# Swin-style attention over image strips: the five engines' orders, the PSUM banks and y's statistics are made anew

## The chip, the cores and the metric

The kernel runs on one NeuronCore of a Trainium2 chip, in one launch. The metric is the device time in microseconds (us) of that launch. Five engines have instruction streams of their own and meet through semaphores: TensorE (PE; its weight loads are shown as PEld), VectorE (DVE), ScalarE (ACT), GpSimd (POOL) and SyncE (SP), which here issues the DMA transfers.

## The reference

The input x has 32 images of 112 x 112 pixels and 96 channels, in float32. Two layers follow each other:

```
x = x + window_attention(group_norm(x))      # windows 7x7, shifted by 3, 3 heads of 32
x = x + (conv5x5_depthwise(g) * alpha + bias) * g + g,   g = group_norm(x)
```

The group norm has 32 groups of three channels and takes mean and variance over a whole image. In the attention each window's 49 tokens give queries, keys and values (96 channels each), scores with a relative position bias and, at the image's edges, a mask, a softmax, the weighted values and a projection. The second group norm needs the statistics of y, the first layer's result, over a whole image.

## The kernel before

The work has two stages. In the first (the attention, "phase_b") an image is cut into 16 vertical strips of 7 columns; a strip holds 16 windows of 49 tokens. 512 strips, numbered t = 16 n + j, go through one after the other. In the second ("phase_c") the depthwise convolution is done as banded products, and its loops are not touched by the diff.

Each engine has a program written out by hand. A helper, `walk`, calls an engine's `step(n, j, ...)` for every strip: within an image the first strips and the last two are written out, and those between them are a loop over two strips; around that is a loop over the images 1 to 29. So the order of the lines in `step` is the order of that engine's work, and semaphores alone tie the engines together.

For a strip t the steps are: PE forms queries (L766) and keys (L774) from the normalised tokens xn, ACT and DVE copy them from PSUM (L476, L656, L664), PE multiplies them to scores in three groups of 6, 6 and 4 windows (L781), DVE adds bias and mask (L644) and takes the row maximum (L651), POOL subtracts it (L421), ACT takes the exponential (L488). PE transposes the result p (L800), ACT copies it to pt (L495), PE multiplies it with the values (L811; v from L791), DVE divides by the sums (L679, L681) to o_norm, PE transposes that (L818), ACT copies it to oT (L482), PE projects (L826), and DVE adds x from xres to form the strip y_strip (L673). SP stores y_strip to y_patch in DRAM and loads xres and xin of later strips.

While image n is worked on, PE transposes the strips of image n + 1 (xin, L751), ACT and DVE copy them to xT (L458, L569), and DVE takes their statistics (L575). PE also transposes each y_strip (L751 again) for y's statistics on DVE (L582). At strip 14 the statistics of both are put together: L592 and L595 aggregate, PE averages over groups (L833, L837), POOL takes the power (L427), and the next image's normalisation (L468) can begin. The results for y are spread to rows (L843, L538) and written to DRAM for the second stage.

There are eight PSUM banks. Scores have three of them, shared with the queries; banks 3 and 4 serve keys, values and the transposes of xin and y_strip, 5 and 6 the p transposes, and 7 the weighted values, o's transposes and part of the projection. A semaphore such as qk_done or y_done counts several operations of a kind, and a wait names a count, for instance

```
pe.wait_ge(q_evac, 2 * t + 1)
pe.wait_ge(k_evac_act, 4 * t + 3)
```

Of the kernel before, what the change touches and what calls it, by code (L numbers as in the profile page):

```python
# [14 lines left out]
F32 = mybir.dt.float32  # L15
# [57 lines left out]
def attention_then_conv(nc, x, qkv_w, qkv_b, proj_w, proj_b, bias_win, taps, alpha, bias, masks, eye, group, out):  # L73
# [7 lines left out]
    with ctx:  # L81
# [6 lines left out]
        ps_scores = ctx.enter_context(nc.psum_tensor("ps_scores", [128, NCH, 512], F32))  # L88
        bank3 = ctx.enter_context(nc.psum_tensor("bank34", [128, 2, 512], F32))
        bank5 = ctx.enter_context(nc.psum_tensor("bank56", [128, 2, 512], F32))  # L90
        bank7 = ctx.enter_context(nc.psum_tensor("bank7", [128, 512], F32))

        def q_bank(i):
            return ps_scores[:, 1 + i, :]

        def bk(b):
            return bank3[:, b - 3, :] if b < 5 else bank5[:, b - 5, :] if b < 7 else bank7[:, :]

        ident = sb("ident", [128, 128])
        small = sb("small", [128, 16])  # L100
        alpha_col, gate_one = small[:, 0:1], small[:, 1:2]
# [7 lines left out]
        xT_done, xT_evac_act, xT_evac_dve, x_stats = sem("xT_done"), sem("xT_evac_act"), sem("xT_evac_dve"), sem("x_stats")  # L109
        xn_done, qk_done, q_evac, k_evac_act, k_evac_dve = (  # L110
            sem("xn_done"), sem("qk_done"), sem("q_evac"), sem("k_evac_act"), sem("k_evac_dve"))
        v_done, v_evac_act, v_evac_dve = sem("v_done"), sem("v_evac_act"), sem("v_evac_dve")
        scores_done, bias_added, max_done, sub_done, exp_done = (
            sem("scores_done"), sem("bias_added"), sem("max_done"), sem("sub_done"), sem("exp_done"))
        pt_done, pt_evac, av_done, recip_done, on_done = (
            sem("pt_done"), sem("pt_evac"), sem("av_done"), sem("recip_done"), sem("on_done"))
        ot_done, ot_evac, proj_done, y_done, yT_done, y_stats = (
            sem("ot_done"), sem("ot_evac"), sem("proj_done"), sem("y_done"), sem("yT_done"), sem("y_stats"))
# [12 lines left out]
        with phase_b:  # L131
# [15 lines left out]
            v_sb = sbb("v_sb", [128, NG, 2, NH, 2, HV])  # L147
# [3 lines left out]
            pt = sbb("pt", [128, NG // 2, NH, 2, TOK])  # L151
# [15 lines left out]
            y_bn = sbb("y_bn", [C, NW, 2, 6])  # L167
            y_agg_in = sbb("y_agg_in", [C, NW, 2, 6])
# [8 lines left out]
            rows_sb = sbb("rows_sb", [128, ROWS])  # L177
# [18 lines left out]
            ACT_KEYS, DVE_KEYS = (0, 1), (2,)  # L196
            QK0 = C + HD

            def key_block(i, h):

                if h == 0:
                    rows_, b, column = slice(C, QK0), q_bank(i), 0
                else:
                    low = (PAD if i else 0) + HD * (h - 1)
                    rows_, b, column = slice(low, low + HD), bk(3 + i), 1
# [8 lines left out]
            def walk(eng, step):  # L214
                def image(n, prev, ahead, last_ahead):
# [3 lines left out]
                    with eng.Fori(first // 2, NW // 2 - 1) as k:  # L219
                        for u in range(2):  # L220
                            step(n, 2 * k + u, u, True, ahead)
                    step(n, NW - 2, 0, True, ahead)
# [7 lines left out]

            def xT_half(slot, b):

                w0, w1 = ((0, 4), (4, WS))[b]
                return (bk(3 + b)[0:C, 0:H * (w1 - w0)].rearrange("c (w i h) -> c w i h", i=NW, h=WS),
                        xT[:, bass.ds(slot, 1), :, w0:w1, :].rearrange("c a i w h -> c w (a i) h"))

            def v_halves(o):
                rows_ = slice(PAD * o, PAD * o + TOK)
                return (v_sb[rows_, :, :, :, o, 0:HD].rearrange("k (m g) a h d -> k m (g a h) d", m=2),
                        bank3[rows_, :, 0:HP * C].rearrange("k m (g d) -> k m g d", d=HD))  # L240
# [8 lines left out]
            def _(sp):  # L249
# [50 lines left out]
                def stage(n, q, prev, ahead, group=0):  # L300
# [3 lines left out]
                    if prev:  # L304
                        sp.wait_ge(y_done, 2 * t)
                    load(xres, n, j, xres_loaded)
                    if ahead:
                        sp.wait_ge(xT_done, 2 * (t + NW + 2))
# [35 lines left out]
                with sp.Fori(1, NW // 3) as k:  # L344
                    for u in range(3):
                        sp.wait_ge(xT_done, 2 * (3 * k + u - 2))
                        load(first_in[u], 0, 3 * k + u, first_loaded[u])
                sp.wait_ge(xT_done, 2 * (NW - 3))
                load(first_in[0], 0, NW - 1, first_loaded[0])
                sp.wait_ge(xT_done, 2 * (NW - 2))  # L350
                load(first_in[1], 1, 0, first_loaded[1])
                sp.wait_ge(xT_done, 2 * (NW + 1))
# [21 lines left out]
                sp.wait_ge(y_done, 2 * NI * NW)  # L374
# [7 lines left out]
            def _(pool):  # L382
# [4 lines left out]
                nc.gpsimd.memset(v_sb[:, :, :, :, :, :], 0.0).then_inc(setup_pool, 1)  # L387
                nc.gpsimd.memset(k_sb[:, :, :, :], 0.0).then_inc(setup_pool, 1)
                nc.gpsimd.memset(p_sb[:, :, :, :], 0.0).then_inc(setup_pool, 1)
                nc.gpsimd.memset(y_bn[:, :, :, :], 1.0).then_inc(setup_pool, 1)  # L390
                nc.gpsimd.memset(y_agg_in[:, :, :, :], 1.0).then_inc(setup_pool, 1)
                nc.gpsimd.memset(minus_half[:, :], -0.5).then_inc(setup_pool, 1)

                pool.wait_ge(setup_pool, 8)
                nc.gpsimd.memset(oT[C:C + 1, :, :, :], 1.0).then_inc(setup_pool, 1)

                for o, lo in enumerate((0, PAD)):
                    pool.wait_ge(setup_pool, 9 + o)
                    nc.gpsimd.memset(v_sb[lo:lo + PAD, :, :, :, o, HD:HV], 1.0).then_inc(setup_pool, 1)
# [18 lines left out]
                def subtract(t, i):  # L418
                    p0, p1 = CHUNKS[i]
                    pool.wait_ge(max_done, NCH * t + i + 1)  # L420
                    nc.gpsimd.tensor_tensor(t_sb[0:PAIRP, p0:p1], t_sb[0:PAIRP, p0:p1],  # L421
                                            mx[0:PAIRP, p0:p1].unsqueeze(3).broadcast_to([PAIRP, p1 - p0, NH, TOK]),
                                            ALU.subtract).then_inc(sub_done, 1)
# [6 lines left out]

                def step(n, j, u, prev, ahead):
# [3 lines left out]
                    if isinstance(j, int) and j == NW - 2:  # L435
                        power(n + 1)

# [740 lines left out]
```

## Time and profile before

| | |
|---|---|
| median of 3 runs | 9094.64 us (9085.6 to 9102.5) |
| profiled execution | 9090.02 us, span 9088.2 us |
| mean granted clock of TensorE | 0.947 of full speed |
| busy in the span: PE, PEld | 8003.4 us (88%), 6686.6 us (74%) |
| busy in the span: DVE, ACT, POOL | 6782.4 us (75%), 5807.5 us (64%), 2286.5 us (25%) |

The busy shares are averages over both stages. The ends of matmuls are modelled, so it is the distance from one start to the next that tells how long a group holds PE.

### The profile page before, as it was taken

What the parts mean: (1) busy time and instruction counts of PE and PEld (TensorE: products, weight loads), DVE (VectorE), ACT (ScalarE), POOL (GpSimd) and SP (SyncE); (2) the same over time, 40 slices, a digit from 0 to 9 for tenths busy, and PEclk for the clock granted to TensorE, in tenths of its full rate; (3) what the DMA queues carried; (4) which work ended last, traced back from release to release, by engine and by line L of the source; (5) the groups of instructions that cost most, each with busy time, mean ns of one, the idle gap of its engine ahead of it and who ended that gap; (6) DMA issues with size and microseconds to landing.
All of it is one profiled execution on the core that took longest, in us unless ns stands there. A gap on an engine that the chain in (4) does not pass through costs nothing. (4 is left out here: it accounts for less than half of the span.)

```text
span 9088.2 us, 324141 instructions
## 1 busy us (share of the span) xinstructions
PE 8003.4 (88%) x118096; PEld 6686.6 (74%) x118096; DVE 6782.4 (75%) x12770; ACT 5807.5 (64%) x10803; POOL 2286.5 (25%) x2136
## 2 busy tenths in 40 slices
PE   7999999999999999999999999999999477777776
PEld 6777777777777777777777777777777366666665
DVE  7888888888888888888888888888887344444443
ACT  5666665656666666666666666666665577777776
POOL 2211111111111111111111111111121254444444
PEclk9999999999999999999999999999999788888888
DMA  3222222222222222222222222222221688888887
GB/s 126 76 73 72 72 73 69 72 70 72 70 73 72 72 73 73 71 73 73 71 72 72 71 73 73 71 71 73 72 77 50 168 177 180 178 177 184 183 180 154
DMA packets 1097220, 875.26 MB, mean 96 GB/s; under 512 B 958885, under 2 KB 981976, under 8 KB 1091844
## 3 DMA queue, kind: packets, MB, share of 16 engines
q1 hardware_dynamic: 1092868, 850.63, 38.7%
q8 instruction: 569, 9.32, 0.5%
q0 software_dynamic: 3584, 13.69, 0.4%
q14 instruction: 199, 1.63, 0.1%
HBM read 509.56 MB, written 355.49 MB: 95 GB/s over the span
## 5 line engine op out<-in xcount | busy, mean ns | idle before, releaser
L421 POOL TENSOR_TENSOR t_sb<-t_sb,mx 113x441 f32<-113x441 f32 (+1 forms) x1536 | 1276.6, 845 | 5323.4 <-DVE mx L651 5323.4
L1075 PE MATMUL bank<-z,band 128*64 128x112 f32 x24576 | 1423.0, 273 | 573.1 <-ACT z L1052 439.9
L488 ACT ACTIVATE p_sb<-t_sb 113x441 f32<-113x441 f32 (+1 forms) x1536 | 818.5, 533 | 1619.6 <-POOL t_sb L421 1562.0
L1075 PEld LDWEIGHTS bank<-z,band 128*64 128x64 f32 x24576 | 1284.8, 145 | 711.4 <-ACT z L1052 563.8
L1052 ACT ACTIVATE z<-y_img,rows 128x116 f32<-128x116 f32 x3072 | 1484.0, 581 | 450.0 <-DMA y_img<-y_patch 381.3
L781 PE MATMUL ps_scores<-k_sb,q_sb 96*49 96x147 f32 x16384 | 1300.3, 302 | 125.7 <-issue 110.0
L1105 DVE SCALAR_TENSOR_TENSOR gated_z<-bank,small,z 128x464 f32<-128x464 f32 x768 | 538.4, 701 | 1144.0 <-PE bank L1075 1136.9
L1084 POOL TENSOR_TENSOR y_img<-gated_z,y_img 128x464 f32<-128x464 f32 x512 | 955.1, 1891 | 1024.0 <-DVE gated_z L1105 1023.9
L781 PEld LDWEIGHTS ps_scores<-k_sb,q_sb 96*49 96x49 f32 x16384 | 1021.1, 129 | 229.0 <-issue 223.6
L811 PEld LDWEIGHTS bank<-v_sb,pt 113*49 113x49 f32 x24576 | 895.7, 128 | 205.3 <-issue 111.5
L644 DVE TENSOR_TENSOR t_sb<-ps_scores,bias_sb 113x441 f32<-113x441 f32 (+1 forms) x1536 | 854.7, 556 | 191.3 <-PE ps_scores L781 184.7
L800 PE MATMUL bank<-ident,p_sb 113*113 113x113 f32 x6144 | 975.3, 282 | 9.8 <-DVE y_strip L673 9.8
L811 PE MATMUL bank<-v_sb,pt 113*49 113x66 f32 x24576 | 926.1, 226 | 0.8 <-ACT oT L482 0.7
L651 DVE TENSOR_REDUCE mx<-t_sb 113x9 f32<-113x441 f32 (+1 forms) x1536 | 863.0, 562 | 52.9
L482 ACT ACTIVATE oT<-bank 96x392 f32<-96x392 f32 x1024 | 528.9, 517 | 481.1 <-PE bank L818 479.7
L800 PEld LDWEIGHTS bank<-ident,p_sb 113*113 113x113 f32 x6144 | 728.7, 178 | 116.5 <-issue 12.6
L791 PE MATMUL bank<-w_qkv,xn 96*49 96x96 f32 x16384 | 782.8, 248 | 0.0
L766 PE MATMUL ps_scores<-xn,w_qkv 96*128 96x392 f32 x2048 | 767.4, 496 | 0.6 <-ACT xn L468 0.6
L791 PEld LDWEIGHTS bank<-w_qkv,xn 96*49 96x49 f32 x16384 | 680.0, 124 | 80.7 <-issue 80.6
L495 ACT ACTIVATE pt<-bank 113x588 f32<-113x588 f32 x1024 | 665.2, 650 | 108.7 <-PE bank L800 98.0
L664 DVE TENSOR_SCALAR k_sb<-bank,b_keys 32x392 f32<-32x392 f32 x1024 | 641.0, 626 | 105.1 <-PE bank L774 87.6
L656 DVE TENSOR_SCALAR q_sb<-ps_scores,small 96x392 f32<-96x392 f32 x1024 | 636.7, 622 | 96.1 <-PE ps_scores L766 67.9
(78 smaller groups left out, 11080.1 us busy)
## 6 DMA issues: line engine op xcount, KB each, us to landing
y_img<-y_patch SPq DMA_DIRECT2D x128, 1392.0 KB, 22.9
out<-y_img SPq DMA_DIRECT2D x512, 294.0 KB
xres<-in_x SPq DMA_DIRECT2D x485, 252.0 KB
xin<-in_x SPq DMA_DIRECT2D x470, 252.0 KB
y_patch<-y_strip SPq DMA_DIRECT2D x1152, 70.9 KB
y_patch<-y_strip SPq DMA_DIRECT2D x384, 73.5 KB
y_patch<-y_strip SPq DMA_DIRECT2D x288, 60.8 KB
xres<-in_x SPq DMA_DIRECT2D x485, 34.1 KB
```

The source lines that it names most:

```text
L421: nc.gpsimd.tensor_tensor(t_sb[0:PAIRP, p0:p1], t_sb[0:PAIRP, p0:p1], mx[0:PAIRP, p0:p1].unsqueeze(3).broadcast_to([PAIRP, p1 - p0, NH, TOK]),
L488: nc.scalar.activation(p_sb[0:PAIRP, :, p0:p1, 0:TOK].rearrange("q h p k -> q p h k"), t_sb[0:PAIRP, p0:p1], ACT.Exp).then_inc(exp_done, 1)
L644: nc.vector.tensor_tensor(t_sb[0:PAIRP, p0:p1].rearrange("q p h k -> q (p h k)"), ps_scores[0:PAIRP, i, 0:NH * TOK * (p1 - p0)], bias_sb[0 ...
L651: nc.vector.tensor_reduce(mx[0:PAIRP, p0:p1], t_sb[0:PAIRP, p0:p1], AX_X, ALU.max).then_inc(max_done, 1)
L766: nc.tensor.matmul(q_bank(i)[0:QK0, 0:HS], w_qkv[:, 0:QK0], xn[:, NP * i:NP * i + NP, 0:TOK], start=True, stop=True).then_inc(qk_done, 1)
L781: mm = nc.tensor.matmul(ps_scores[PAD * a:PAD * a + TOK, i, at:at + NH * TOK], q_sb[:, TOK * w:TOK * w + TOK], k_sb[:, w, :, :].rearrange( ...
L791: mm = nc.tensor.matmul(bank3[PAD * o:PAD * o + TOK, g // 2, at:at + C], xn[:, 4 * g + 2 * o + a, 0:TOK], w_qkv[:, 2 * C:3 * C], start=Tru ...
L800: mm = nc.tensor.transpose(bk(b)[0:PAIRP, at:at + PAIRP], p_sb[0:PAIRP, h, pair:pair + 2, :].rearrange("q o k -> q (o k)")[:, 0:PAIRP], id ...
L811: mm = nc.tensor.matmul(av[PAD * a:PAD * a + TOK, 2 * g:2 * g + 2, h, :], pt[0:PAIRP, g, h, a, :], v_sb[0:PAIRP, NG // 2 * m + g, a, h, :, ...
L1052: zz = nc.scalar.activation(z[g % 3][:, i, :], img[:, c, :], ACT.Identity, bias=rows[u][:, 2, c:c + 1], scale=rows[u][:, 1, c:c + 1])
L1075: mm = nc.tensor.matmul(conv_bank(g)[rows_, BLK * i + b0:BLK * i + b0 + OUTB], band[:, block, CG * g + i, rows_], z[g % 3][:, i, NWB * blo ...
L1084: engine.tensor_tensor(part, v[g % 3][:, :, :], part, ALU.add).then_inc(done, 1)
```

## The change

The steps stay the same; where they stand, which bank they use and how they are signalled changes.

- `step` of PE, DVE and ACT is written in another order. In strip t's step PE now does the second p transposes, the weighted values, o's transposes and the projection of t - 1, two score groups and the first p transposes of t, and the keys, queries, values and first score group of t + 1.
- The banks are given anew to suit that, and v_sb and pt have two buffers each.
- Each kind of operation, and each half or third of it, has a semaphore of its own that counts strips (`after(eng, signal, t, ago)`), and a step waits for every operation that it depends on, also for those that read a buffer before it is written anew.
- y's statistics are not taken from transposes. POOL subtracts a row of pivots (the mean of x, and a constant of the projection) from y_strip, squares the difference and adds both to sums, in four operations of 112 x 672. PE adds the sums over pixels once per image with 14 small products, DVE forms mean and variance from them.
- The last strip of the next image is transposed once more ahead of its place, so that its statistics can be taken from PSUM.
- The loop over two strips has one pair of strips less in it, and two more strips are written out at an image's end.

The core of the diff:

```
-            ACT_KEYS, DVE_KEYS = (0, 1), (2,)
+            B_PT, B_AV, B_OT, B_V = (2, 6), (2, 6), (4, 4), 6
+            B_SCORES, B_Q, B_K, B_X, B_PROJ = (1, 5, 3), (3, 5), 0, (1, 0), (4, 5)
...
+            def after(eng, signal, t, ago=0):
+                count = t - ago + 1
+                if not (isinstance(count, int) and count < 1):
+                    eng.wait_ge(signal, count)
...
-                    with eng.Fori(first // 2, NW // 2 - 1) as k:
+                    with eng.Fori(first // 2, NW // 2 - 2) as k:
...
+                        nc.gpsimd.tensor_tensor(y_dev[:, 0], strip, row, ALU.subtract).then_inc(y_summed, 1)
+                        pool.wait_ge(y_summed, 4 * t + 1)
+                        nc.gpsimd.tensor_tensor(y_dev[:, 1], y_dev[:, 0], y_dev[:, 0], ALU.mult).then_inc(y_summed, 1)
+                        nc.gpsimd.tensor_tensor(y_acc[:, 0], y_acc[:, 0], y_dev[:, 0], ALU.add).then_inc(y_summed, 1)
...
                 def step(n, j, u, prev, ahead):
...
+                    row_max(t, 0)
+                    if prev:
+                        normalise_out(t - 1, 0)
+                    add_bias(t, 2, kind_of(j))
...
+                    if prev:
+                        residual(t - 1, 1 - u, *before(n, j))
...
+                    if ahead:
+                        move_xT(t + NW + 1, ahead_of(n, j)[1], t + 2)
+                    if more:
+                        add_bias(t + 1, 0, 0 if last else kind_of(j + 1 if isinstance(j, int) else j))
...
                 def scores(t, i, xT_used=None):
+                    for half in range(2):
+                        after(pe, q_evac[half], t)
+                        for h in range(NH):
+                            after(pe, k_evac[h][half], t)
...
-                    if prev:
-                        transposes(y_strip[1 - u], yT_done)
```

First place: PE, one strip. Before, from the p transposes of a strip to its values; "x12" counts equal products, and y_strip's transposes stand between p's and o's.

```order
L800 MATMUL bank<-ident,p_sb 113x113 x3
L766 MATMUL ps_scores<-xn,w_qkv 128x392 x2
L774 MATMUL bank<-xn,w_qkv 64x392 x2
L811 MATMUL bank<-v_sb,pt 49x2x33 x12
L800 MATMUL bank<-ident,p_sb 113x113 x6
L751 MATMUL bank<-ident,y_strip 96x112 x7
L818 MATMUL bank<-ident,o_norm 96x113 x4
L781 MATMUL ps_scores<-k_sb,q_sb 49x147 x6
L811 MATMUL bank<-v_sb,pt 49x2x33 x12
L781 MATMUL ps_scores<-k_sb,q_sb 49x147 x10
L818 MATMUL bank<-ident,o_norm 96x113 x4
L791 MATMUL bank<-w_qkv,xn 49x96 x16
```

In the changed kernel PE has this from the first score group of a strip on (psum is the one tensor of all banks; L936 scores, L973 p transposes, L987 weighted values, L918 keys, L999 o's transposes, L908 queries).

```order
L936 MATMUL psum<-k_sb,q_sb 49x147 x6
L973 MATMUL psum<-ident,p_sb 113x113 x6
L987 MATMUL psum<-v_sb,pt 49x2x33 x12
L936 MATMUL psum<-k_sb,q_sb 49x147 x4
L226 REGISTER_ALU
L918 MATMUL psum<-xn,w_qkv 64x392 x2
L936 MATMUL psum<-k_sb,q_sb 49x147 x6
L987 MATMUL psum<-v_sb,pt 49x2x33 x12
L999 MATMUL psum<-ident,o_norm 96x113 x4
L908 MATMUL psum<-xn,w_qkv 128x392 x2
L999 MATMUL psum<-ident,o_norm 96x113 x4
```

The y_strip row is gone, and score groups, weighted values, keys and queries of three strips stand between o's transposes and what they need.

Second place: POOL, two strips at an image's end. Before, it has the three subtractions of each strip (the first two are one row) and, at strip 14, the power.

```order
L421 TENSOR_TENSOR t_sb<-t_sb,mx 113x441 x2
L421 TENSOR_TENSOR t_sb<-t_sb,mx 113x294
L427 TENSOR_TENSOR stat<-var_eps,minus_half 96x2
L416 DMA band_dram<-in_taps 5x28x96 x5
L421 TENSOR_TENSOR t_sb<-t_sb,mx 113x441 x2
L421 TENSOR_TENSOR t_sb<-t_sb,mx 113x294
```

In the changed kernel, at the same place:

```order
L456 TENSOR_TENSOR t_sb<-t_sb,mx 113x441 x2
L456 TENSOR_TENSOR t_sb<-t_sb,mx 113x294
L462 TENSOR_TENSOR stat<-var_eps,minus_half 96x2
L488 TENSOR_TENSOR y_dev<-y_strip,pivot_row 112x672
L490 TENSOR_TENSOR y_dev<-y_dev 112x672
L491 TENSOR_TENSOR y_acc<-y_acc,y_dev 112x672
L493 TENSOR_TENSOR y_acc<-y_acc,y_dev 112x672
L451 DMA band_dram<-in_taps 5x28x96 x5
L456 TENSOR_TENSOR t_sb<-t_sb,mx 113x441 x2
L456 TENSOR_TENSOR t_sb<-t_sb,mx 113x294
```

Four operations on the strip before stand between one strip's subtractions and the next one's.

Third place: PE, what it waits for ahead of score groups, in the loop over two strips. Before:

```order
L879 ISA [waits q_evac]
L882 REGISTER_ALU [waits k_evac_dve,k_evac_act]
L781 MATMUL ps_scores<-k_sb,q_sb 49x147 [waits bias_added]
L781 MATMUL ps_scores<-k_sb,q_sb 49x147 x5
L888 REGISTER_ALU [waits pt_evac]
L811 MATMUL bank<-v_sb,pt 49x2x33 [waits ot_evac]
```

In the changed kernel, the group of four windows and the keys behind it:

```order
L936 MATMUL psum<-k_sb,q_sb 49x147 [waits k_evac_head0_1,q_evac1,k_evac_head1_1,k_evac_head2_0,k_evac_head2_1,k_evac_head1_0,pt_evac0,k_evac_head0_0,q_evac0]
L936 MATMUL psum<-k_sb,q_sb 49x147 x3
L913 REGISTER_ALU
L226 REGISTER_ALU [waits xT_evac1]
L918 MATMUL psum<-xn,w_qkv 64x392 [waits xn_done1,xn_done0]
```

Three or four waits ahead of a score group have become nine.

## Rows read from the trace of the kernel before

**Rows 1.** Busy time of the engines in the attention stage (start:end; length, then busy).

```profile
core 0: us, PE busy (x) PEld busy (x) DVE busy (x) ACT busy (x) POOL busy (x), PEclk, DMA share, GB/s
110.00:7058.00 6948.00, 6521.14 (x93026) 5357.03 (x93020) 5916.14 (x11593) 4250.69 (x7660) 1310.68 (x1590) 0.97 0.27 72
```

**Rows 2.** Timeline of PE in steady strips: start us, length us, operation.

```profile
3002.62 0.85 PE L800 MATMUL bank<-ident,p_sb 113*113 113x113 f32 x6
3003.73 0.87 PE L751 MATMUL bank<-ident,y_strip 112*96 112x112 f32 x7 [0.27 <-ACT k_sb L476]
3004.44 0.55 PE L818 MATMUL bank<-ident,o_norm 113*96 113x113 f32 x4
3004.92 0.96 PE L781 MATMUL ps_scores<-k_sb,q_sb 96*49 96x147 f32 x12
3005.71 0.87 PE L811 MATMUL bank<-v_sb,pt 113*49 113x66 f32 x24
3006.41 1.43 PE L781 MATMUL ps_scores<-k_sb,q_sb 96*49 96x147 f32 x20
3008.00 0.60 PE L818 MATMUL bank<-ident,o_norm 113*96 113x113 f32 x4 [0.17 <-DVE o_norm L681]
...
3011.14 0.55 PE L800 MATMUL bank<-ident,p_sb 113*113 113x113 f32 x3
3011.53 0.84 PE L751 MATMUL bank<-ident,xin 112*96 112x112 f32 x7
...
3012.53 1.50 PE L766 MATMUL ps_scores<-xn,w_qkv 96*128 96x392 f32 x4
...
3015.46 0.85 PE L800 MATMUL bank<-ident,p_sb 113*113 113x113 f32 x6
...
3025.53 0.84 PE L766 MATMUL ps_scores<-xn,w_qkv 96*128 96x392 f32 x2
```

**Rows 3.** Timeline of DVE at an image's end: the residual of three strips.

```profile
3101.40 0.92 DVE L673 TENSOR_TENSOR y_strip<-bank,xres 112x384 f32<-112x384 f32 x2
...
3120.02 0.92 DVE L673 TENSOR_TENSOR y_strip<-bank,xres 112x384 f32<-112x384 f32 x2
...
3139.29 0.92 DVE L673 TENSOR_TENSOR y_strip<-bank,xres 112x384 f32<-112x384 f32 x2
```

**Rows 4.** Busy time of the engines in about one steady strip.

```profile
3000.00:3013.00 13.00, 12.57 (x184) 10.31 (x183) 11.48 (x23) 8.48 (x16) 2.50 (x3) 1.00 0.26 70
```

**Rows 5.** Timeline of DVE in a steady strip: the two statistics of y.

```profile
3005.03 1.02 DVE L582 BATCH_NORM_STATS2 y_bn<-bank 96x448 f32 x2
```

**Rows 6.** Groups of POOL by shape: busy us in all, mean ns of one, idle before.

```profile
L1084 POOL TENSOR_TENSOR y_img<-gated_z,y_img 128x464 f32<-128x464 f32 x512 | 955.1, 1891 | 1024.0 <-DVE gated_z L1105 1023.9
L421 POOL TENSOR_TENSOR t_sb<-t_sb,mx 113x441 f32<-113x441 f32 x1024 | 950.4, 928 | 5323.4 <-DVE mx L651 5323.4
L421 POOL TENSOR_TENSOR t_sb<-t_sb,mx 113x294 f32<-113x294 f32 x512 | 346.8, 677 | 0.0
```

**Rows 7.** A wait instruction of PE's sequencer (min/median/max ns); waits of PEld put down to "issue".

```profile
L893 PEldq EVENT_SEMAPHORE  x512: 51/51/51, 81.2 to 7030.9; - x171
...
PEld ps_scores L781 <- issue: 223.6, 512, 4.4
```

**Rows 8.** SP's DMA issues behind an image's end, and the page's transfer with a landing time.

```profile
3140.41 1.29 SPq L279 DMA_DIRECT2D xres<-in_x  x3
3142.01 1.25 SPq L279 DMA_DIRECT2D xin<-in_x  x3
...
3157.69 1.30 SPq L279 DMA_DIRECT2D xres<-in_x  x3
...
y_img<-y_patch SPq DMA_DIRECT2D x128, 1392.0 KB, 22.9
```

**Rows 9.** PE's wait at an image's start; busy time and clock of two stretches there.

```profile
3130.82 1.71 PE L781 MATMUL ps_scores<-k_sb,q_sb 96*49 96x147 f32 x12 [3.57 <-issue]
...
3123.00:3130.00 7.00, 4.25 (x47) 2.72 (x45) 5.42 (x11) 3.81 (x8) 0.00 (x0) 0.95 0.33 84
3130.00:3137.00 7.00, 6.18 (x66) 5.59 (x68) 3.62 (x7) 0.75 (x2) 1.23 (x2) 0.56 0.10 24
```

More of the change, by code:

```diff
@@ L770, in keys @@
                     for i in range(2):
[L771 to L778 removed]
+                        low = PAD * i
@@ new lines, in keys, with scores @@
+                        nc.tensor.matmul(bk(B_K)[low:low + C - HD, 0:HS], w_qkv[:, QK0:2 * C], xn[:, NP * i:NP * i + NP, 0:TOK],
+                                         start=True, stop=True).then_inc(k_done[i], 1)
+                def scores(t, i, xT_used=None):
+                    p0, p1 = CHUNKS[i]
+                    for half in range(2):
+                        after(pe, q_evac[half], t)
+                        for h in range(NH):
+                            after(pe, k_evac[h][half], t)
+                    if i == 0:
+                        if xT_used is not None:
+                            pe.wait_ge(xT_evac[0], xT_used)
+                    elif i == 1:
+                        after(pe, y_done[1], t, 2)
+                    else:
+                        after(pe, pt_evac[0], t, 1)
@@ L786, in values @@
-                def values():
+                    mm.then_inc(scores_done[i], 1)
+                def values(t):
+                    for i in range(2):
+                        after(pe, xn_done[i], t)
+                    after(pe, on_done[1], t, 2)
+                    after(pe, pt_evac[1], t, 2)
                     for g in range(NG):
@@ new lines, in step @@
+                        weighted_values(t - 1, 1 - u, 0)
+                    scores(t, 2)
+                    if more:
+                        keys(t + 1, transposed)
+                    scores(t, 1)
+                    if prev:
+                        weighted_values(t - 1, 1 - u, 1)
+                    if end_near and ahead:
+                        transpose_x_last(*ahead_of(n, j), t)
+                    if prev:
+                        transpose_o(t - 1, 0)
+                    if more:
+                        for i in range(2):
+                            queries(t + 1, i)
@@ L916, in step @@
+                    if prev:
+                        transpose_o(t - 1, 1)
+                    if second:
+                        after(pe, bias_added[0], t)
+                        y_sums(n - 1)
                     if last:
+                        after(pe, on_done[0], t, 1)
+                        if more:
+                            pivot_form(n + 1)
                         row_forms(n + 1)
                     if more:
-                        queries(t + 1)
-                        keys(s if ahead else None)
@@ new lines, in step @@
+                    if ahead:
+                        transpose_x(*ahead_of(n, j), t, 1)
+                    if second and not ahead:
+                        pe.wait_ge(y_moments_done, 5 * n - 4)
+                    if more:
+                        scores(t + 1, 0, transposed + 1 if ahead else transposed)
+                walk(pe, step)
+                t = NI * NW - 1
+                transpose_p(t, 1, more=False)
+                weighted_values(t, 1, 0)
+                weighted_values(t, 1, 1)
@@ L950, in _ @@
+                transpose_o(t, 0)
+                transpose_o(t, 1)
+                project(t, 0, False)
+                project(t, 1, False)
+                for half in range(2):
+                    after(pe, y_done[half], t)
+                after(pe, on_done[0], t)
+                y_sums(NI - 1)
+                pe.wait_ge(y_moments_done, 5 * NI)
                 pe.wait_ge(rows_evac, NI)
```

725 lines of the change are left out of this document (421 added, 304 removed).

## The prediction

> **What bounds the kernel now.** I read the profile by stages first. The attention stage (110 to 7058 us) holds TensorE busy for 6521 of 6948 us, VectorE for 5916, ScalarE for 4251 and GpSimd for 1311 [rows 1]. The convolution behind it takes the rest of the span, 9088 - 7058 = 2030 us. The diff leaves the convolution's loops alone, and the load of the first image ahead of 110 us apart from small setup, so both stay as they are.
>
> Next I read PE's timeline over one steady strip. From one set of six p transposes to the next it is 12.84 us (3002.62 to 3015.46), and between the queries of the next strip 13.00 (3012.53 to 3025.53); 12.92 on average, so 512 strips make 6615 us [rows 2]. What makes up the rest is the image ends, read from the residual's starts: there two strips last 18.62 and 19.27 us, 12.1 us more than two plain ones, 31 times [rows 3]. Within a strip PE is close to its own pace, which the starts show, since a start tells how long the group before held PE. The six p transposes at 3002.62 hold it 1.11 us, though three of that size take 0.39, hence six 0.78: 0.33 us is a wait for the keys' copies, of which the row itself names 0.27. The twenty score passes at 3006.41 hold it 1.59 us where twelve take 0.79, hence twenty 1.32: 0.27 us is a wait for o_norm. So 0.60 us of this strip is waiting and 12.24 is PE at its own pace. VectorE comes second, with 11.48 us in 13.0; ScalarE has 8.48 and GpSimd 2.50 [rows 4].
>
> **The change part by part.**
>
> *y's statistics.* The seven transposes of y_strip leave PE: 3003.73 to 3004.44, 0.71 us a strip. Two y statistics leave VectorE: 1.02 us [rows 5]. PE's own pace is then 12.24 - 0.71 = 11.53 us, and VectorE's sum 11.48 - 1.02 = 10.46. Per image there come back 14 small products, a pivot product, five small VectorE operations and seven extra transposes for the next image's last strip; with 0.71 us for seven transposes this is 1 to 2 us an image, which I count with the image ends.
>
> *y's sums on GpSimd.* Each strip gains four tensor operations on 112x672, behind the three subtractions. No such shape runs before. Nearest row: the subtraction, 928 ns at 441 elements and 677 at 294, hence 1.71 ns an element and 928 + 231 x 1.71 = 1.32 us at 672. Far row: the convolution's strided add, 1.89 us at 464 elements, hence 2.74 us [rows 6]. The new operands lie side by side like the subtraction's, so I take 1.35 us, with 1.32 and 2.74 as ends. GpSimd then has 2.53 + 5.4 = 7.9 us a strip (ends 7.8 and 13.5), hidden under PE at the near end and the bound at the far one.
> The Trainium skill speaks against this part: "GPSIMD Engine Reference", section 4.1, puts elementwise work on VectorE and calls GpSimd about two times slower on two inputs. Its section 3.1 gives 4497 ns for 2048 elements; an estimate from that is 1.48 us for 672, by which GpSimd would have 8.4 us a strip and the sum would stay the same.
> The sums also queue ahead of the next strip's subtractions. They start at y's residual, which in the new order has two VectorE operations behind it in its pass, about 1.0 us at 11.48/23 each [rows 4]. So they end 4 x 1.35 + 0.3 (an allowance for three waits) - 1.0 = 4.7 us into the next strip, and the subtractions at 7.2. The p transposes that need the first exponentials stand in PE's last quarter, from about 9 us on. That leaves 1 to 2 us; 0.5 us more per operation uses it up.
>
> *The order.* Strip t's scores now alternate with the weighted values of t-1 and the keys and queries of t+1, as the order pieces show. Both waits found above should end, because what PE waited for is issued earlier: o_norm has score groups and keys of other strips ahead of it, and the key copies have the values and the projection behind them. What is late next is the chain that goes round with the strip on ScalarE: key copies, oT copies, exponentials, xT, v and pt copies, normalisation. Its whole sum is 8.48 us against 11.5, so there is room, and 1.0 us on VectorE (11.53 - 10.46). Cover gone, each late microsecond would cost 512 us in all.
>
> *One signal per operation.* The loop's two strips on PE hold 56 semaphore waits before and 140 after, and 31 instructions a strip that only wait, where there were 3. One takes 51 ns on PE's sequencer [rows 7], so 28 more take 1.43 us. Below: nothing, since the sequencer runs ahead while matmuls queue; the score group at 3006.41 starts with no idle time put down to it though three waits precede it. Above: all 1.43. For the weight loads of the first score group the profile does name "issue", 223.6 us in 512 [rows 7]; less 31 jumps of 3.57 us (below) that is 113 us, 0.2 each. I take 0.1 us a strip, nearer to nothing, because PE itself idled little of it: 11.63 us a strip. Gain: (12.92 - 11.63) x 512 = 660 us.
>
> *The transfers.* Their number stays, but SyncE's queue gets less time. Behind an image end it needs 17.3 us for one strip (3140.41 to 3157.69: twelve pieces of y and the borders) [rows 8]. At 11.63 a strip this leaves it 5.7 us behind. The xin load is issued 1.6 us behind xres's start; its landing is in no row of its own, and lies between the 1.25 us of its issues and, scaled from 22.9 us for 1392 KB to 294 KB, 4.8; I take 3. By my count of groups PE reads it 2.5 us ahead of the residual's place, 9 us after the residual that releases it. So it comes 5.7 + 1.6 + 3 - 9 = 1.3 us late once, and about 1 us at the next strip of twelve pieces: 2.3 us an image, + 70 us. Ends: nothing, and 6 us an image, + 185.
>
> *Image ends.* Of the 12.1 us, 3.57 is PE idle at the jump back to the image loop, with no engine named. Behind it the mean clock of 7 us is 0.56, mostly at 1.2 of 2.4 GHz, after 7 us in which PE was busy 4.25 [rows 9]; that costs about 3 us, and the other long strip has such a stretch too. The new end has one aggregation on VectorE instead of two and takes the last strip's statistics earlier, but the jump stays, and the loop body grows from six written strips to eight. I take 11 us: - 30 us; ends 7 and 16.
>
> Sum, against the profiled execution's own 9090.0 us (its span is 9088.2; the median of the runs shown is 9094.6, 0.05% away): 9090 - 660 + 70 - 30 = 8470 us.
>
> **The rivals.**
> A. *The signals eat the gain.* All exposed: 11.53 + 1.43 = 12.96 us a strip, 9090 to 9110 with the image ends as they are; half exposed, 12.25 us and 8750. For it: up to nine waits ahead of each score group. Against: the sequencer was seen ahead of PE.
> B. *GpSimd becomes the bound, and the kernel slower.* At 2.74 us an operation it has 13.5 us, 13.6 with some waiting: 9090 + 0.68 x 512 = 9440. It decides from (12.92 - 2.53)/4 = 2.6 us an operation on; between 1.9 and 2.6 it takes part of the gain. Against: the operands have no stride, and the subtraction, made beside a busy VectorE, stays at 928 ns.
> C. *Better than the sum.* No exposed signals, no late loads, other small waits gone, image ends at 8 us: 11.4 us a strip, 9090 - 778 - 127 = 8190.
> D. *The image ends grow.* VectorE's and ScalarE's image loops grow too, to 401 and 366 instructions, and may wait at the jump as PE does. In series with PE's that is twice 3.57 us more, 222 us: 8690. The Trainium skill's "Runtime: NRT & Kernel Launch", section Instruction fetch mechanics, has a rule for it: a taken branch to a page that is not held forces a fetch. The 3.57 us of PE agree in kind; no row here shows it on the other two.
>
> **How the numbers follow.** The sum as it stands, with strips of 11.4 to 11.9 us (8350 to 8610): 0.52. A, 12.0 to 12.9 us: 0.17, of which 0.02 lies within 0.2%. B, 0.09, and 0.02 for other ways to be slower. C: 0.12. D: 0.08. A measurement of this kernel tells about 0.2% from no change. So faster 0.87, same 0.02, slower 0.11. The range 8200 to 8950 takes in most of C, D and A, and leaves out B.
>
> **What would show it.** Right: no transposes of y_strip on PE and no y statistics on VectorE; four 112x672 rows on GpSimd near 1.35 us; queries 11.6 us apart; convolution 2030 us. Wrong in a step: idle PE put down to "issue" ahead of score groups (A); exponentials that wait for subtractions held behind y_acc (B); xin transposes that wait for a DMA behind an image end; two long strips at image ends above 38 us in sum (D). The forecast is wrong as a whole if steady strips are not below 12.3 us.

## The result, and the profile after

The changed kernel takes 8712.78 us (median of 4 runs, 8705.2 to 8720.3) against 9090.12 us: ratio 0.9583, 95% interval 0.9566 to 0.9599. It is 4.2% faster. Its profiled execution took 8720.3 us (span 8718.5), at a mean clock of 0.935.

The steady strip came out close to the forecast (11.63 us). PE in the changed kernel, start, length, operation:

```profile
3011.12 1.50 PE L908 MATMUL psum<-xn,w_qkv 96*128 96x392 f32 x4
...
3014.40 0.59 PE L878 MATMUL psum<-ident,xin 112*96 112x112 f32 x4
...
3016.90 0.45 PE L878 MATMUL psum<-ident,xin 112*96 112x112 f32 x3
3017.28 0.96 PE L936 MATMUL psum<-k_sb,q_sb 96*49 96x147 f32 x12
3018.17 0.85 PE L973 MATMUL psum<-ident,p_sb 113*113 113x113 f32 x6
3018.95 0.90 PE L987 MATMUL psum<-v_sb,pt 113*49 113x66 f32 x24
3019.68 0.67 PE L936 MATMUL psum<-k_sb,q_sb 96*49 96x147 f32 x8
3020.18 0.83 PE L918 MATMUL psum<-xn,w_qkv 96*64 96x392 f32 x4
3020.84 0.92 PE L936 MATMUL psum<-k_sb,q_sb 96*49 96x147 f32 x12
...
3022.82 1.50 PE L908 MATMUL psum<-xn,w_qkv 96*128 96x392 f32 x4
```

The queries of two strips stand 11.70 us apart (3011.12 to 3022.82), where before it was 12.84 and 13.00 [rows 2]. No row names a wait, and the busy time of this stretch says the same, PE 11.70 of 11.70 us; no other engine is near it (compare [rows 4]; GpSimd has less here than the 8.5 us of 3058.07 to 3069.77, as this strip comes behind an image's first, in which the sums are set anew with fewer operations):

```profile
core 0: us, PE busy (x) PEld busy (x) DVE busy (x) ACT busy (x) POOL busy (x), PEclk, DMA share, GB/s
3011.12:3022.82 11.70, 11.70 (x178) 9.56 (x176) 10.11 (x21) 8.35 (x15) 7.29 (x6) 1.00 0.32 84
```

GpSimd's new groups, by shape (count, busy us, mean ns), answer to [rows 6]:

```profile
L493 POOL TENSOR_TENSOR y_acc<-y_acc,y_dev 112x672 f32<-112x672 f32 x480 | 773.8, 1612 | 0.0
L488 POOL TENSOR_TENSOR y_dev<-y_strip,pivot_row 112x672 f32<-112x672 f32 x480 | 772.8, 1610 | 1449.9 <-DVE y_strip L785 1449.9
L491 POOL TENSOR_TENSOR y_acc<-y_acc,y_dev 112x672 f32<-112x672 f32 x480 | 772.6, 1610 | 0.0
L490 POOL TENSOR_TENSOR y_dev<-y_dev 112x672 f32<-112x672 f32 x480 | 627.1, 1306 | 37.6
```

The loss lies at the image ends. I took the start of every residual (the addition of x that forms y_strip; the first of its two halves) and averaged over the images 2 to 29. A plain strip is one away from an image's end. An image is 218.25 us long before and 207.67 after. Without sixteen plain strips (16 x 12.92 and 16 x 11.70) that leaves 11.5 us an image before and 20.5 after. So the strips gave 1.22 x 512 = 625 us, and the image ends took back 9 us in each of these images. From the first residual to the last the stage fell by 365 us (from 6948 to 6584), so the ends took back some 260 us in all; in the last two images, which lack a part of the steps, it was less. The pieces of one such end, on PE (the bracket is idle time and what ended it):

```profile
3149.47 0.92 PE L936 MATMUL psum<-k_sb,q_sb 96*49 96x147 f32 x12
3150.22 0.86 PE L987 MATMUL psum<-v_sb,pt 113*49 113x66 f32 x24
3154.33 0.96 PE L878 MATMUL psum<-ident,xin 112*96 112x112 f32 x7 [3.25 <-DMA xin<-in_x]
3155.08 0.96 PE L999 MATMUL psum<-ident,o_norm 113*96 113x113 f32 x4
3155.83 2.77 PE L908 MATMUL psum<-xn,w_qkv 96*128 96x392 f32 x4
...
3163.52 0.85 PE L973 MATMUL psum<-ident,p_sb 113*113 113x113 f32 x6 [0.85 <-DVE var_eps L711]
...
3180.54 0.82 PE L973 MATMUL psum<-ident,p_sb 113*113 113x113 f32 x6 [2.46 <-issue]
```

First, in the order of time, the seven transposes of the next image's last strip, placed ahead for its statistics, wait 3.25 us for their load, and behind them PE runs at half clock: the queries hold it 2.62 us (3155.83 to the next start at 3158.45) in place of the 1.33 of plain strips. Then 0.85 us for var_eps. Then the jump back to the image loop, 2.46 us without a named engine. VectorE and ScalarE stand there at the same time and as long:

```profile
3181.61 0.61 DVE L754 TENSOR_REDUCE mx<-t_sb 113x9 f32<-113x441 f32 x1 [2.86 <-issue]
```

```profile
3180.38 0.73 ACT L540 ACTIVATE xn<-xT,stat 96x392 f32<-96x392 f32 x1 [2.78 <-issue]
```

One strip later come the products of y's sums. They hold PE 2.39 us, and then it goes on at 1.2 GHz, at a granted clock of 0.50. PE's rows (at the end of the image before), and windows with the granted clock: behind the products, behind the jump and behind the late load (the columns are those of the window above):

```profile
2994.18 2.46 PE L1021 MATMUL psum<-mean_col,y_acc 112*96 112x2 f32 x28
2996.57 1.53 PE L950 MATMUL psum<-w_qkv,xn 96*49 96x96 f32 x32
2998.03 0.98 PE L878 MATMUL psum<-ident,xin 112*96 112x112 f32 x4
2998.94 2.50 PE L1012 MATMUL psum<-w_proj,oT 97*64 97x96 f32 x28
```

```profile
2998.00:3007.00 9.00, 9.00 (x75) 7.39 (x73) 4.35 (x8) 3.66 (x6) 3.46 (x3) 0.50 0.26 74
3183.00:3189.00 6.00, 5.66 (x45) 4.23 (x46) 3.29 (x8) 1.74 (x4) 0.86 (x1) 0.50 0.24 62
3155.00:3158.00 3.00, 3.00 (x11) 2.05 (x9) 1.58 (x3) 1.69 (x3) 0.00 (x0) 0.50 0.28 71
```

Taking each distance between PE's starts in this image (3150 to 3215 us) against the median of the same distance in plain strips gives, in us: late load 3.3, the seven transposes 0.75, half clock behind them 1.6; group statistics with the wait 1.4; rows and pivots 0.9; jump 2.5, half clock behind it 3.7 (0.4 of it a wait for xn); y's products 2.4, half clock behind them 4.7. The sum is 21.2, for the mean of 20.5.

Not every image has all of these pieces: behind the products the granted clock fell in 24 of the first 31 images, behind the jump in 14 of 28. All waits of PE for loads of xin and at the jump are in two rows of the view of waits (sum us, times, longest):

```profile
PE psum L878 <- DMA xin<-in_x: 114.4, 39, 3.5
PE psum L973 <- issue: 73.8, 28, 4.1
```

### The profile page after: what moved, and what is told of

Read it like the earlier page. It is cut to its first block and busy times, and to the rows that moved or that the text cites. A ratio compares the mean times of both kernels' runs of the same rounds, so it can differ in the third digit from the quotient of the medians.

```text
span 8718.5 us, 343377 instructions
## 1 busy us (share of the span) xinstructions
PE 7835.1 (90%) x115691; PEld 6526.6 (75%) x115691; DVE 6170.4 (71%) x11808; ACT 5828.4 (67%) x10835; POOL 5255.3 (60%) x4155
## 5 line engine op out<-in xcount | busy, mean ns | idle before, releaser
L548 ACT ACTIVATE k_sb<-psum,b_keys 32x392 f32<-32x392 f32 x2048 | 1144.3, 581 | 1176.9 <-PE psum L936 1125.7
L1281 PE MATMUL psum<-z,band 128*64 128x112 f32 x24576 | 1409.9, 272 | 562.6 <-ACT z L1258 433.3
L1281 PEld LDWEIGHTS psum<-z,band 128*64 128x64 f32 x24576 | 1274.8, 144 | 697.6 <-ACT z L1258 561.0
L936 PE MATMUL psum<-k_sb,q_sb 96*49 96x147 f32 x16384 | 1360.6, 298 | 2.7 <-issue 2.0
L936 PEld LDWEIGHTS psum<-k_sb,q_sb 96*49 96x49 f32 x16384 | 992.7, 127 | 305.6 <-issue 294.6
L746 DVE TENSOR_TENSOR t_sb<-psum,bias_sb 113x441 f32<-113x441 f32 (+1 forms) x1536 | 855.8, 557 | 231.8 <-PE psum L936 230.1
L973 PE MATMUL psum<-ident,p_sb 113*113 113x113 f32 x6144 | 911.5, 287 | 94.1 <-issue 73.8
L987 PE MATMUL psum<-v_sb,pt 113*49 113x66 f32 x24576 | 932.3, 226 | 0.2 <-ACT pt L572 0.2
L973 PEld LDWEIGHTS psum<-ident,p_sb 113*113 113x113 f32 x6144 | 723.2, 186 | 275.5 <-issue 199.1
L987 PEld LDWEIGHTS psum<-v_sb,pt 113*49 113x49 f32 x24576 | 839.4, 127 | 59.2 <-issue 6.5
L950 PE MATMUL psum<-w_qkv,xn 96*49 96x96 f32 x16384 | 803.7, 252 | 0.0
L908 PE MATMUL psum<-xn,w_qkv 96*128 96x392 f32 x2048 | 802.0, 514 | 0.0
```

Source lines behind the costliest of these rows:

```text
L548: nc.scalar.activation(dst, src, ACT.Identity, bias=shift).then_inc(k_evac[h][i], 1)
L746: nc.vector.tensor_tensor(t_sb[0:PAIRP, p0:p1].rearrange("q p h k -> q (p h k)"), bk(B_SCORES[i])[0:PAIRP, 0:NH * TOK * (p1 - p0)], bias_s ...
L908: nc.tensor.matmul(bk(B_Q[i])[0:QK0, 0:HS], w_qkv[:, 0:QK0], xn[:, NP * i:NP * i + NP, 0:TOK], start=True, stop=True).then_inc(q_done[i], 1)
L936: mm = nc.tensor.matmul(bk(B_SCORES[i])[PAD * a:PAD * a + TOK, at:at + NH * TOK], q_sb[:, TOK * w:TOK * w + TOK], k_sb[:, w, :, :].rearran ...
L950: mm = nc.tensor.matmul(bk(B_V + g // 2)[PAD * o:PAD * o + TOK, at:at + C], xn[:, 4 * g + 2 * o + a, 0:TOK], w_qkv[:, 2 * C:3 * C], start= ...
L973: mm = nc.tensor.transpose(bk(b)[0:PAIRP, at:at + PAIRP], p_sb[0:PAIRP, h, pair:pair + 2, :].rearrange("q o k -> q (o k)")[:, 0:PAIRP], id ...
```

## The experiments

Each was run against the kernel before; the changed kernel's ratio to compare with is 0.9583. The table's columns behind the ratio are worked out from each profiled execution as above, over the images 2 to 29: the distance between the residuals of two strips in us (12>13 is from strip 12 to 13), an image, and the time per image in which the granted clock is 0.50, that is 1.2 GHz. "4>6" are two strips; two plain ones are 23.39. An edit can shift line numbers, so the same operation has another L in some kernels.

```
kernel      median us   ratio [95% interval]       plain  12>13  13>14  14>15  15>0   0>1    4>6   image   1.2 GHz
before      9090.1                             12.92  12.84  18.58  19.21  12.84  12.84  25.84 218.25  13.4
changed     8712.8      0.9583 [0.9566, 0.9599]   11.70  19.20  12.85  16.32  15.14  14.08  24.82 207.67  19.0
wide        8743.4      0.9630 [0.9613, 0.9647]   11.70  19.46  13.24  16.12  14.20  11.65  29.24 209.24  19.4
swapped     8767.1      0.9650 [0.9635, 0.9666]   11.70  19.68  13.45  15.97  14.71  11.27  28.74 209.07  18.3
xin_early   8635.4      0.9503 [0.9487, 0.9520]   11.70  14.42  13.26  17.03  15.90  14.78  24.65 205.32  20.2
two         8675.6      0.9534 [0.9517, 0.9550]   11.70  20.34  13.47  14.26  15.32  14.39  24.17 207.18  21.3
loads       8569.6      0.9417 [0.9391, 0.9444]   11.70  14.51  12.81  16.74  15.68  14.52  23.39 202.87  15.6
loads_wide  8429.5      0.9276 [0.9264, 0.9288]   11.70  14.53  13.34  16.70  14.20  11.60  23.39 198.97   6.5
best        8388.2      0.9225 [0.9213, 0.9237]   11.70  14.41  14.01  14.11  14.18  11.61  23.39 196.92   5.7
fewer       8752.1      0.9613 [0.9596, 0.9630]   11.70  20.12  13.16  16.21  15.42  14.14  24.66 208.94  22.3
more        9184.6      1.0105 [1.0071, 1.0139]   12.83  18.89  14.07  16.67  16.60  15.68  25.62 222.81  22.6
pool_none   8716.7      0.9598 [0.9569, 0.9626]   11.70  19.16  12.69  16.48  15.43  14.96  24.26 208.21  20.6
pool_more1  8757.3      0.9640 [0.9624, 0.9656]   11.70  18.95  12.52  16.61  15.79  14.36  24.55 208.01  19.2
pool_more2  9068.3      0.9976 [0.9964, 0.9989]   12.08  20.03  13.34  18.04  18.71  15.56  24.16 218.20  28.3
```

### The clock behind y's products: wide, swapped

wide:
```
-            mean_col = sbb("mean_col", [H, 2])
+            mean_col = sbb("mean_col", [H, 64])
...
-  matmul(bk(B_Y_SUMS)[0:C, 2 * s:2 * s + 2], y_acc[:, s, w, :], mean_col[:, :], ...)
+  matmul(bk(B_Y_SUMS)[0:C, 64 * s:64 * s + 64], y_acc[:, s, w, :], mean_col[:, :], ...)
```

> Against the changed kernel (8713 us). Edit: the 14 small products of y's sums keep their count and their weights, but multiply with 64 equal columns in place of 2. Theory N (narrow products): the stretch at 1.2 GHz that follows them once per image (10.2 us at half clock, some 4.7 us lost) comes from PE's passing only two columns a pass; with 64 it stays at 2.4 GHz, the 28 passes hold PE about as long as now (2.39 us), and the time falls by 4.7 x 31 = 146 us to about 8570. Rival: the fall of the clock comes from something else (the idle time at the jump one strip earlier, or the mere run of weight loads): the stretch at 1.2 GHz stays and the time stays within 20 us of 8713.

swapped:
```
+  matmul(bk(B_Y_SUMS)[0:C, 0:2 * C] as (s c), mean_col[:, :], y_acc[:, :, w, :], ...)   # mean_col is [H, C]
+  tensor_tensor(y_masked, bk(B_Y_SUMS)[0:C, 0:2 * C], ident[0:C, 0:C] for both s, ALU.mult)
+  tensor_reduce(y_sums_sb[:, 0:4:2], y_masked, AX_X, ALU.add)
```

> Edit: operands of y's sums exchanged: 7 products (14 passes) whose weights are equal values and whose moving part is 192 columns of y_acc; VectorE picks the diagonal with two small operations more per image. Theory N: no stretch at 1.2 GHz behind them, and PE is held about 1.2 us in place of 2.39; 4.7 + 1.2 - up to 0.6 for VectorE's two operations, 31 times: 8550 (8530 to 8575). Rival: only the products' own time goes, the clock still falls: 8675 to 8713.

The mechanism of theory N showed, the time did not. In wide the products take as long, and the 9 us behind them are at full clock:

```profile
3035.05 2.52 PE L1021 MATMUL psum<-mean_col,y_acc 112*96 112x64 f32 x28
```

```profile
3037.50:3046.50 9.00, 9.00 (x153) 7.72 (x154) 7.40 (x18) 4.05 (x8) 3.80 (x3) 1.00 0.23 56
```

The clock fell behind the products in none of the first 31 images, in place of 24. The strips 15>0 and 0>1 get 3.4 us shorter together. But the strips 4 and 5 get 4.4 us longer, so the kernel is no faster (8743 us). There PE now waits for loads, 2.2 us an image in place of 0.6, and the clock falls behind that wait: the time at 1.2 GHz went from 7.6 us to nothing at 15>0 and 0>1, and from 1.7 to 7.8 at 4>6. The row of all such waits:

```profile
PE psum L878 <- DMA xin<-in_x: 161.3, 67, 3.4
```

67 waits in place of 39. swapped does the same at 0>1 and 4>6; its 14 passes of 192 columns hold PE 2.37 us, so they save no time of their own, and that part of its expectation was wrong. In both the jump stands where it stood, so it is not what made the clock fall behind the products. What is full is SP's queue. SP in wide, behind an image's end (SPq is SP's sequencer):

```profile
3036.27 3.90 SPq L316 DMA_DIRECT2D y_patch<-y_strip  x4
...
3041.85 0.36 SPq L355 DMA_DIRECT2D rows_dram<-rows_sb  x1
3042.41 0.79 SPq L359 DMA_DIRECT2D y_patch<-rows_sb  x2
3043.38 1.16 SPq L364 DMA_DIRECT2D y_patch<-rows_sb  x3
3044.86 1.37 SPq L303 DMA_DIRECT2D xres<-in_x  x3
...
3056.56 1.32 SPq L303 DMA_DIRECT2D xres<-in_x  x3
...
3068.54 1.32 SPq L303 DMA_DIRECT2D xres<-in_x  x3
...
3078.51 1.17 SPq L364 DMA_DIRECT2D y_patch<-rows_sb  x3
```

The loads of xres follow each other at 11.7 and 12.0 us with issues packed between them: the backlog of the first strip is not worked off when the next twelve pieces come at strip 4. Over the strips 0 to 4 of an image SP stands at no wait of 0.3 us or more in wide; in the changed kernel, whose strips behind the products are longer, it stands at waits for 1.0 us there.

### The queue of SP: xin_early, loads, loads_wide

xin_early: of the twelve store pieces of strip 11, six are issued one stage later, behind the loads, and there xin goes first.
```
+  if ahead and j == NW - 3:
+      wait xT_done; load(xin, n + 1, j + 2, xin_loaded)
+      wait y_done;  load(xres, n, j, xres_loaded)
+      store(n, j - 2, parts=slice(1, 2)); store(n, j - 1)
-  store(n, j - 1)
+  store(n, j - 1, parts=slice(0, 1) if ahead and j == NW - 4 else slice(None))
```

> Edit: at an image's end SP holds back half of the twelve store pieces of strip 11 and issues the load of the next image's last strip first. Theory L (late load): PE's wait of 3.3 us ahead of the extra transposes of that strip and the 1.2 GHz stretch behind it (1.6 us) come from the load being issued behind twelve store pieces and xres; both go, 4.9 x 31 = 152 us, to about 8560. Rival: the wait moves: the statistics' chain behind it (group means, spreads, the wait for var_eps) or the residual that waits for the later xres and stores takes the time up, 8650 to 8713; the clock falls at another wait.

The wait of 3.3 us went (12>13 from 19.20 to 14.42 us; PE's waits for xin from 114 us to 26), but of the expected 152 us only 77 were seen: each of 13>14, 14>15, 15>0 and 0>1 became 0.4 to 0.8 us longer, and the time at 1.2 GHz did not fall (20.2 us an image). At 12>13 it went from 5.2 us to nothing, and from 14>15 to 0>1 it grew from 10.9 to 16.7. Both accounts were half right.

```profile
PE psum L888 <- DMA xin<-in_x: 26.3, 22, 2.9
```

loads: xin_early, and the border rows are stored at other strips.
```
+ROWS_AT = (6, 7, 10, 11)
-  if group == 0 and q < PR: save_rows(n - 1, q)
+  if j in ROWS_AT: save_rows(n - 1, ROWS_AT.index(j))
...
-  with sp.Fori(1, NW // 4 - 1) as group:     # SP's loop over groups of four strips
+  for group in range(1, NW // 4 - 1):        # is written out
```

> Edit: xin_early, and SP stores the border rows of the image before at strips 6, 7, 10 and 11 in place of strips 0 to 3; the narrow products stay. Theory S (SP's queue): the widened products gained no time because SP's queue is full from strip 0 to strip 4 of an image (12 pieces, then 6 pieces and border rows four times, then 12 pieces), so the load for strip 4 comes late as soon as PE is not slowed by its clock. Here the late loads at strips 4 and 5 (1.4 us an image in the changed kernel) go as well: 8635 - 43 = 8590. Rival: the late loads at strips 4 and 5 come from the DMA transfers' own time, not SP's order: they stay, 8635, or come at strips 6 to 8 instead.

> Edit: loads and wide together. Theory S with N: PE waits for no load at strips 4 and 5 and the clock does not fall behind the products, so what the wide products gave at strips 0 and 1 (3.4 us an image) is kept: 8590 - 3.4 x 31 = 8485. Rival: the chain takes it up elsewhere again (clock falls behind another wait, or another queue is full): 8560 to 8600.

Strips 4 and 5 are plain ones in both (23.39), and PE's waits for xin are down to 12 us. SP stands at waits for 11 us over the strips 0 to 3 in loads. The transfers are the same ones, so theory S holds: it was the order of SP's issues, not the transfers' time. That SP's loop is written out as well was not run by itself; in wide and xin_early SP has no idle time above 0.3 us at strips 3 to 10 other than at waits, so the loop's jump there is too short to make up the late loads.

```profile
PE psum L889 <- DMA xin<-in_x: 12.3, 21, 0.9
```

With the queue free, the wide products bring what they did not bring alone: 8569.6 to 8429.5 us. 15>0 and 0>1 get 4.4 us shorter, which makes 136 us in 31 images, and the strips 4 and 5 stay plain. The same edit gives 140 us here and nothing where SP is full. (There its median is 31 us longer, but kernels with equal strips differ by as much, see fewer and pool_more1.)

### The jump: two

```
-  with eng.Fori(1, NI - 2) as n:
-      image(n, True, True, True)
+  with eng.Fori(0, (NI - 4) // 2) as m:
+      image(2 * m + 1, True, True, True)
+      image(2 * m + 2, True, True, True)
+  image(NI - 3, True, True, True)
...                                           # SP's image loop likewise
```

> Edit: the image loop's body holds two images, so 13 jumps back are taken in place of 28. Theory J (jump): the idle 2.5 us of PE, VectorE and ScalarE at strip 15 and the 1.2 GHz stretch behind it (3.7 us) belong to the taken jump; 15 of them go, 15 x 6.2 = 93 us, to about 8620, and the images without a jump show neither. Rival: the stall belongs to the straight code of an image's end, which is fetched anew in any case, jump or not: 8700 to 8720.

```profile
PE psum L977 <- issue: 33.8, 13, 2.9
```

13 stalls in place of 28, in the images 2, 4 and so on to 26, so the stall belongs to the taken jump. Straight code shows none: in images without a jump 14>15 is 11.7 us, a plain strip. Of the 93 us only 37 are seen. The 6.2 us a jump were read from one image in which the clock fell; it falls behind half of the jumps, and on average a jump's 14>15 is 16.32 - 11.70 = 4.6 us above a plain strip. Then 14>15 is 2.1 us shorter on average, but 12>13 is 1.1 longer and the time at 1.2 GHz grew to 21.3 us: a part of the price was paid elsewhere. The Trainium skill's "Runtime: NRT & Kernel Launch", section Instruction fetch mechanics, has the rule that a taken branch to a page not held forces a fetch; the count of stalls, which halves with the jumps, agrees. That the stall is such a fetch, no run shows.

### All together: best

> Edit: loads_wide, two images in the loop body of PE, VectorE, ScalarE and GpSimd, and PE without the 20 waits a strip that earlier waits of its own imply. If the parts add up: 8485 - 38 (two) - 0 to 50 (signals) = 8400 to 8450. If the clock falls at other places in exchange: 8450 to 8550.

8388.2 us, 0.9225 of the kernel before and 325 us below the changed kernel. The parts add up (8429.5 - 38 = 8391, with nothing for the signals). What is left of an image's end is 196.92 - 187.2 = 9.7 us.

### The signals: fewer, more

fewer:
```
-  for half in range(2):
+  for half in range(2 if i == 0 else 0):     # scores: q_evac and k_evac once a strip
...
-  after(pe, xn_done[i], t)                   # queries, values: keys have waited already
```

> Edit: PE leaves out 20 semaphore waits a strip that its own earlier waits already imply (queries and keys ahead of the second and third score group, xn ahead of queries and values). Theory of the prediction: the sequencer runs ahead of PE, a strip costs 0 to 0.1 us less (11.70 to 11.6), 8660 to 8713. Rival A (signals exposed at 51 ns each): 1.0 us a strip, 8200.

more:
```
+  def known_done(t):
+      for signal in bias_added + max_done + sub_done + exp_done + recip_done:
+          after(pe, signal, t, 2)
+  known_done(t)                             # ahead of the second and third score group
```

> Edit: PE waits for 28 semaphores a strip more (14 ahead of the second and 14 ahead of the third score group), all of strips that are long done. Theory: the sequencer runs ahead of PE, as fewer waits changed nothing in the steady strip (11.697 us either way): 11.70 to 11.9 us, 8713 to 8815. Rival A: 28 x 51 ns = 1.43 us a strip, 13.1 us and 9440.

Twenty waits fewer change nothing: the strip is 11.70 us in both. (The execution is 39 us longer all the same; it lies in the image ends, 12>13 and the time at half clock, and shows how far these scatter when PE's instructions shift by little.) Twenty-eight more, in two places, cost 1.13 us a strip, four fifths of 28 x 51 ns, and make the kernel 1% slower than the one before. PE in a steady strip of more:

```profile
3077.40 0.90 PE L993 MATMUL psum<-v_sb,pt 113*49 113x66 f32 x24
3078.87 0.71 PE L942 MATMUL psum<-k_sb,q_sb 96*49 96x147 f32 x8 [0.56 <-DVE rc L792]
3079.38 0.86 PE L918 MATMUL psum<-xn,w_qkv 96*64 96x392 f32 x4
3080.39 0.96 PE L942 MATMUL psum<-k_sb,q_sb 96*49 96x147 f32 x12 [0.16 <-issue]
```

From the weighted values to the four-window scores it is 1.47 us, in the changed kernel 0.73 (3018.95 to 3019.68): the 14 waits there come through whole (14 x 51 = 714 ns), though the bracket puts part of it down to a VectorE operation that was done long before. Ahead of the six-window group it is 0.35. So the waits of the change are hidden, and 14 more ahead of one group are not: the sequencer's lead does not reach that far.

### GpSimd: pool_none, pool_more1, pool_more2

```
pool_none:  -  the four operations of a strip, but for an image's first strip; y's statistics are not computed
...
pool_more:  +  for again in range(1 or 2):
            +      tensor_tensor(y_more[:, again], y_dev[:, 0], y_dev[:, 1], ALU.add)
```

> Leaves out GpSimd's four operations of y's sums in all strips but the first of an image (one operation on one element stands in for them, so y's statistics are not computed). Theory: GpSimd lies off the path and disturbs no other engine, the strip stays at 11.70 us and the time within 30 us of 8713. Rival B in part: GpSimd is felt, by late subtractions or by slowing VectorE: the strip falls to 11.5, some 8610.

> Edit: one addition of 112 x 672 more on GpSimd a strip, behind the four: its sum grows from 8.6 to about 10.3 us. Theory of the prediction: 1 to 2 us of slack ahead of the subtractions, so a strip of 11.7 to 12.0 us, 8713 to 8870. Rival: no slack is left at 1.6 us an operation, and each microsecond comes through: 13.3 us, 9530.

> Edit: two such additions more: GpSimd's sum is some 11.9 us, above the strip. Theory: GpSimd or the chain through it is the bound, a strip of 12.5 to 13.5 us, 9120 to 9640, so that the change would have lost its gain. Rival: the order absorbs it, 11.9 to 12.2 us, 8815 to 8970.

Without the four operations, and with a fifth, the strip is 11.70 us to the last digit: GpSimd's work is hidden whole and lengthens no strip. A sixth makes every other strip 12.44 us (mean 12.08), with exponentials that wait for the subtractions:

```profile
3074.09 0.58 ACT L567 ACTIVATE p_sb<-t_sb 113x441 f32<-113x441 f32 x1 [0.72 <-POOL t_sb L457]
3074.97 1.09 ACT L567 ACTIVATE p_sb<-t_sb 113x441 f32<-113x441 f32 x2 [0.31 <-POOL t_sb L457]
3086.52 0.58 ACT L567 ACTIVATE p_sb<-t_sb 113x441 f32<-113x441 f32 x1 [1.43 <-POOL t_sb L457]
```

That is 0.38 x 512 = 195 us, and the image ends grow as well (218.2 - 16 x 12.08 = 24.9 us); the gain is nearly gone. The slack was thus between 1.6 and 3.2 us. Why pool_more1's median lies 45 us above the changed kernel was not settled: its profiled execution is 20 us above the changed kernel's, its strips are equal, and its image is 0.3 us longer (10 us).

## Why the prediction was right and where it was wrong

- **y's statistics and the two waits.** Right in size: forecast 11.53 us for PE's own pace and 11.63 with signals, measured 11.70. The signals gave nothing of it (fewer). The distances of PE's starts show where the pace lies above the sum: the transposes of xin, now in two groups, hold PE 0.52 + 0.38 = 0.90 us, where one group of seven held it 0.67 (3011.53 to 3012.20).
- **GpSimd.** Forecast 1.35 us an operation; measured 1.61 with two tensors and 1.31 for the square, so 6.1 us for the four in place of 5.4. They cost nothing, as forecast. The slack was larger than forecast: beyond these 6.1 us another 1.6 is free and 3.2 is not, so by the prediction's own count it was at least 2.3 us, where the forecast had 1 to 2. The estimate from the Trainium skill's "GPSIMD Engine Reference", section 3.1, was 1.48 us; the trace is 9% above it with two tensors and 12% below it for the square.
- **Signals.** The forecast "nearer to nothing" was right (rival A falls), but not by as wide a margin as it sounded: 28 more, in two places, cost 1.13 us a strip.
- **Transfers.** The sum (+ 70 us) named late loads at the strips behind an image end. There they cost 24.82 - 23.39 = 1.4 us an image, 44 us. The larger one was missed: the load of the next image's last strip, which the change reads earlier than all others, comes behind twelve store pieces and costs 3.3 us and 1.6 at half clock in the image shown, some 150 us at that rate; taking it away gave 77 (xin_early).
- **Image ends: the step that failed.** "I take 11 us: - 30 us." They measured 20.5 us against 11.5. With the transfers that is + 260 us over all images, where the sum had + 40; this and the strips at 11.70 in place of 11.63 bring 8470 to some 8725, against the 8720 of the profiled execution. The new ends were counted by their operations (the products of y's sums at 1 to 2 us together with all the rest), and not by what the clock does behind them: 2.4 us for the products and 4.7 at half clock, which wide and swapped show to be the products' own. Where the prediction saw half clock behind the idle time of the old kernel's ends, it did not ask which new pieces would bring more of it.
- **Rival D** came nearest in time (8690), by another road. VectorE and ScalarE do stand still at the jump, 2.86 and 2.78 us, but beside PE and not in series with it; PE's own idle time there, 2.46 us, is shorter than the 3.57 before [rows 9].

The time lies in the range, but 100 us above the likeliest case's own bounds and 243 us above the sum: the range held it because it had been drawn for the rivals, not because the sum was right about the image ends.

## What to carry to other kernels

Price the rare piece (an image's end) by its starts and its clock, not by its operations: here the nine microseconds by which an image's end grew took back some four tenths of what all strips gained. When a stall is removed and the time stays, look for the queue that the stall had been feeding: the same edit won nothing with SP's queue full and 140 us once the queue was rearranged. A wait or an operation that costs nothing has a margin; an experiment that adds more of the same until it costs something says how large it is.

## What the runs showed of the hardware that was not expected

- Behind 28 passes of two columns TensorE's granted clock fell to 0.50 in 24 of 31 images, for 7.6 us an image on average (some 10 in the image shown); behind 28 passes of 64 columns, which held PE about as long (2.45 against 2.39 us by the starts), and behind 14 of 192 columns (2.37 us), it stayed at 1.00 in all 31.
- Time at half clock moved from one place to another: with a wait of 3.3 us removed it was 20.2 us an image, against 19.0 before that edit; with the wide products it went from the strips behind the products to the strips 4 and 5, 19.4 us an image in all.
- GpSimd's tensor operation on 112 x 672 took 1.61 us with two tensors and 1.31 us where both operands are the same one.
- Idle time at a taken jump back over a long loop body: 2.5 to 2.9 us on three engines at the same time in the image shown, with 13 of them in place of 28 when the body holds two images. PE shows none above 0.1 us in the strips 6 to 11, where the short loop over two strips jumps.
